# Edges on 128 partitions, and one addition per step in a graph kernel

**Profile.** The page is one execution under the profiler, slowest core; times in us unless marked ns, Lnnn a source line. Parts: engine busy times, 40 slices in busy tenths (PEclk is TensorE's granted clock), DMA queues, the critical chain, the costliest instruction groups (busy, mean ns, idle before and its releaser), DMA issues. The chain is left out here.

```text
span 18609.4 us, 200091 instructions
## 1 busy us (share of the span) xinstructions
PE 9655.5 (52%) x45592; PEld 8526.7 (46%) x45593; DVE 8013.3 (43%) x19346; ACT 2081.6 (11%) x4380; POOL 12768.7 (69%) x12625
## 2 busy tenths in 40 slices
PE   0471104888868233333787875777763333333333
PEld 0231104877743133332777775777763333333333
DVE  6997714555530133334555554333333222322222
ACT  0350000111136000000111111111110000000000
POOL 0577776777767777774767665666656777677775
PEclk9795555555579555555555555555555555555555
DMA  1470001111159211112111122111122111211111
GB/s 45 179 284 2 2 2 15 25 25 25 25 157 300 54 26 26 26 26 42 26 26 26 26 25 26 24 24 24 24 20 33 28 28 28 32 28 28 28 28 28
DMA packets 788971, 856.81 MB, mean 46 GB/s; under 512 B 330764, under 2 KB 618188, under 8 KB 788669
## 3 DMA queue, kind: packets, MB, share of 16 engines
q0 software_dynamic: 393440, 370.17, 13.0%
q1 hardware_dynamic: 395482, 486.09, 8.0%
HBM read 395.97 MB, written 457.57 MB: 46 GB/s over the span
## 5 line engine op out<-in xcount | busy, mean ns | idle before, releaser
L238 POOL DMA_INDIRECT prop_rows<-node_table,prop_index x3520 | 3321.7, 944 | 1294.5 <-issue 1113.0
L238 POOL DMA_INDIRECT typed_rows<-typed_table,typed_index x3520 | 3384.9, 962 | 1199.5 <-issue 1119.5
L326 PE MATMUL prop_sums<-prop_rows,prop_mask 128*128 128x64 f32 x7040 | 1614.9, 424 | 2990.1 <-DMA prop_rows<-node_table,prop_index 2959.8
L326 PEld LDWEIGHTS prop_sums<-prop_rows,prop_mask 128*128 128x128 f32 x7040 | 1534.6, 330 | 3070.4 <-issue 3070.4
L326 PE MATMUL typed_sums<-typed_msg,typed_mask 128*128 128x64 f32 x7040 | 1591.7, 419 | 2063.3 <-DVE typed_msg L382 1673.3
L326 PEld LDWEIGHTS typed_sums<-typed_msg,typed_mask 128*128 128x128 f32 x7040 | 1511.7, 326 | 2190.2 <-issue 2190.2
L1171 POOL DMA_INDIRECT order_b<-move_b_what,move_b_at x1700 | 2009.2, 1182 | 672.8 <-issue 517.0
L238 POOL DMA_INDIRECT attention_rows<-node_table,attention_index x1760 | 1766.5, 1004 | 920.8 <-issue 447.5
L238 POOL DMA_INDIRECT cosine_rows<-node_table,cosine_index x1760 | 1674.7, 952 | 930.4 <-issue 502.2
L352 DVE TENSOR_TENSOR prop_mask<-rec_a,prop_numbers 128x1024 f32<-128x1024 f32 x440 | 537.3, 1222 | 2729.7 <-PE prop_sums L326 2729.6
L326 PE MATMUL attention_sums<-attention_msg,attention_mask 128*128 128x65 f32 x3520 | 807.4, 421 | 639.5 <-DVE attention_msg L423 629.1
(11 more groups left out here) (280 smaller groups left out, 14494.8 us busy)
## 6 DMA issues: line engine op xcount, KB each, us to landing
typed_table<-y_buf SPq DMA_DIRECT2D x442, 448.0 KB, 3.9
typed_table<-spare SPq DMA_DIRECT2D x440, 448.0 KB, 3.0
typed_rows<-typed_table,typed_index POOLq DMA_INDIRECT x3520, 2.4
prop_rows<-node_table,prop_index POOLq DMA_INDIRECT x3520, 2.5
cosine_rows<-node_table,cosine_index POOLq DMA_INDIRECT x1760
attention_rows<-node_table,attention_index POOLq DMA_INDIRECT x1760, 2.5
order_b<-move_b_what,move_b_at POOLq DMA_INDIRECT x1700, 2.5
node_table<-tab SPq DMA_DIRECT2D x8, 1666.0 KB, 18.1
```

The lines of the kernel that those rows point to most:

```text
L238: pool.indirect_dma_start(rows[s.slot][:, j, :], None, table, bass.IndirectOffsetOnAxis(ap=index[s.slot][:, j:j + 1], axis=0),).then_inc(g ...
L326: mm = pe.matmul(sum_ap(s.slot, j), mask[s.slot][:, j, :], what, start=(j % per == 0), stop=(j % per == per - 1), skip_group_check=True)
```

**Old kernel.**

| | us |
|---|---|
| median of 3 runs | 18601.43 |
| lowest and highest | 18599.33, 18615.4 |
| the profiled execution's own time | 18611.24 |
| its span in the profile | 18609.4 |
| busy: PE, DVE, ACT, GpSimd (POOL) | 9655.5, 8013.3, 2081.6, 12768.7 |

**Computes.**

```python
N, D, E, R = 12500, 64, 212500, 65
h = relu(layernorm(x)); x = x + L0(h)   # two relational convolutions
h = relu(layernorm(x)); x = x + L1(h)   # cosine
h = relu(layernorm(x)); x = x + L2(h)   # attention
h = relu(layernorm(x)); x = x + L3(h)   # two propagations

def rgcn_conv(x, src, dst, edge_type, W_r, W_root, b):   # L0, with relu and a residual product
    seg = dst * R + edge_type
    agg = segment_sum(x[src], seg, N * R).reshape(N, R, D)
    cnt = segment_sum(ones(E), seg, N * R).reshape(N, R, 1)
    return einsum('nrd,rdk->nk', agg / maximum(cnt, 1), W_r) + x @ W_root + b

# L1: Wh = h @ W + b; the weight of an edge is adj * softplus(c0 * deg + c1) * (row != col)
#     times the cosine of Wh[row] and Wh[col]; positive and negative parts have own factors
prop = segment_sum((base * sim)[:, None] * Wh[col], row, N)
# L2: e = exp(leaky_relu(s_src[src] + s_dst[dst], 0.2))
h_prime = segment_sum(e[:, None] * h[dst], src, N) / segment_sum(e, src, N)[:, None]
# L3: h1 = propagate(h), h2 = propagate(h1), (h + h1 + h2) * 0.3 @ W.T + b
propagate = segment_sum(norm[:, None] * x[row], col, N)
```

**Patch.** Edges lie on 128 partitions with 1,664 columns in place of 125 with 1,700; the last partition holds 1,172 edges and 492 filled places, which go to spare rows behind the tables. Loads and the store of the records are divided at partition 112, and the last partition is apart. The records of order b are scattered 26 to a step in place of 25. Each block gets at least one tile, so that the 8 tiles of a step lie in at most 8 neighbouring blocks. PE first writes zeros over the PSUM region of the step (one bf16 matmul per bank), then adds each tile's result at the column that a register gives, the place of its block counted from the step's first. DVE adds the whole region, 8 neighbouring blocks, to `acc` in one instruction. The new rows of `tiles_a` and `tiles_b` that hold these columns are made in `scale_blocks`; `acc` is 7 blocks longer.

```diff
-EP = 125
-EC = E // EP
+EP = P
+EC = 1664
+EL = E - (EP - 1) * EC
+EPAD = EC - EL
...
-SC = 25
+SC = 26
...
+SPLIT = 512 - 4 * (D + 1)
+
+
+def load_regions(nc, row, g, aw):
+
+    _, values = nc.values_load_multi_w_load_instructions(
+        row[:, bass.ds(g * G, G)], engines=[ENG.PE], min_val=0, max_val=(G - 1) * aw + (SPLIT if aw > D else 0),
+        skip_runtime_bounds_check_because="blocks of one step differ by at most one from tile to tile")
+    return values
...
-        sums = [ps(f"sums{s}", [P, banks, 512]) for s in range(2)]
+        sums = [ps(f"sums{s}", [P, banks * 512]) for s in range(2)]
+        zeros = sb("zeros", [P, 512], BF16)
...
                 def sum_up(s):
+                    regions = load_regions(nc, region_row, s.g, aw)
                     pe.wait_ge(masked, s.g + 1)
                     if weighs:
                         pe.wait_ge(weighed, (s.g + 1) * KW)
                     elif kind == "plain":
                         pe.wait_ge(gathered[s.slot], (s.half + 1) * (16 * G))
 
-                    wait_positive(pe, added, (s.g - 1) * G)
+                    wait_positive(pe, added, s.g - 1)
+                    for k in range(banks):
+                        pe.matmul(sums[s.slot][:, k * 512:k * 512 + per * aw], zeros[:, 0:P], zeros[:, 0:per * aw],
+                                  start=True, stop=False, skip_group_check=True)
                     for j in range(G):
                         if kind == "count":
                             what = kinds[s.slot][:, j, :]
@@ -323,8 +338,8 @@
                             what = rows[s.slot][:, j, 0:aw]
                         else:
                             what = msg[s.slot][:, j, :]
-                        mm = pe.matmul(sum_ap(s.slot, j), mask[s.slot][:, j, :], what,
-                                       start=(j % per == 0), stop=(j % per == per - 1), skip_group_check=True)
+                        mm = pe.matmul(sums[s.slot][:, bass.ds(regions[j], aw)], mask[s.slot][:, j, :], what,
+                                       start=False, stop=(j == G - 1), skip_group_check=True)
                     mm.then_inc(summed, 1)
...
                 def add_sums(s):
-                    offsets = load_blocks(nc, ENG.DVE, acc_row, s.g)
+                    first, = load_blocks(nc, ENG.DVE, acc_row, s.g, n=1)
                     dve.wait_ge(summed, s.g + 1)
-                    for j in range(G):
-
-                        wait_positive(dve, added, s.g * G + j)
-                        to = acc[:, bass.ds(offsets[j], aw)]
-                        dve.tensor_tensor(to, to, sum_ap(s.slot, j), ALU.add).then_inc(added, 1)
+
+                    wait_positive(dve, added, s.g)
+                    to = acc[:, bass.ds(first, G * WIDE)].rearrange("p (h j w) -> p h j w", h=banks, w=WIDE)[:, :, :, 0:aw]
+                    of = sums[s.slot][:, :].rearrange("p (h x) -> p h x", h=banks)[:, :, 0:per * aw].rearrange(
+                        "p h (j w) -> p h j w", w=aw)
+                    dve.tensor_tensor(to, to, of, ALU.add).then_inc(added, 1)
...
+                sp.wait_ge(padded, 5)
                 for to, of in ((s_i, src), (d_i, dst), (t_i, etype), (w1, ew), (w2, ew2)):
-                    sp.dma_start(to[:, :], of.rearrange("(p c) -> p c", c=EC)).then_inc(loaded, 16)
+                    for a, b in ((0, 112), (112, last)):
+                        sp.dma_start(to[a:b, :], of[a * EC:b * EC].rearrange("(p c) -> p c", c=EC)).then_inc(loaded, 16)
+                    sp.dma_start(to[last:EP, 0:EL], of[last * EC:E].rearrange("(a c) -> a c", a=1)).then_inc(loaded, 16)
...
+                for to, value in ((s_i, NB * P), (d_i, NB * P), (t_i, 0), (w1, 0.0), (w2, 0.0)):
+                    dve.memset(to[EP - 32:EP, EL:EC], value).then_inc(padded, 1)
                 dve.memset(falls[:, :], 0.0).then_inc(done, n.up())
-                dve.wait_ge(loaded, 112)
+                dve.wait_ge(loaded, 16 * 18)
...
-def find_places(dve, c, t, key, place, k, turn):
+def find_places(dve, c, t, key, place, k, turn, past):
 
     dve.memset(place, 0.0).then_inc(k.sem, k.up())
+    k.wait(dve)
+
+    dve.tensor_scalar(place[EP - 32:EP, EL:EC], t["order"][EP - 32:EP, :], past[0], past[1], ALU.add, ALU.mult).then_inc(k.sem, k.up())
...
-def scale_blocks(dve, tiles_of, k):
+def scale_blocks(dve, t, tiles_of, k):
 
     k.wait(dve)
     dve.tensor_scalar(tiles_of[32:64, :], tiles_of[32:64, :], float(WIDE), None, ALU.mult).then_inc(k.sem, k.up())
+    first = t["first"][64:128, :]
+    dve.tensor_copy(first, tiles_of[64:128, :].rearrange("p (g j) -> p g j", j=G)[:, :, 0]).then_inc(k.sem, k.up())
+    k.wait(dve)
+    dve.tensor_tensor(tiles_of[64:128, :].rearrange("p (g j) -> p g j", j=G), tiles_of[64:128, :].rearrange("p (g j) -> p g j", j=G),
+                      first.unsqueeze(2).broadcast_to([64, NG, G]), ALU.subtract).then_inc(k.sem, k.up())
+    k.wait(dve)
+    past = t["past"]
+    dve.tensor_scalar(past[96:128, :], tiles_of[96:128, :], float(G // 2), float(SPLIT), ALU.is_ge, ALU.mult).then_inc(k.sem, k.up())
+    dve.tensor_scalar(tiles_of[64:96, :], tiles_of[64:96, :], float(D), None, ALU.mult).then_inc(k.sem, k.up())
+    k.wait(dve)
+    dve.scalar_tensor_tensor(out=tiles_of[96:128, :], in0=tiles_of[96:128, :], scalar=float(D + 1), in1=past[96:128, :],
+                             op0=ALU.mult, op1=ALU.add).then_inc(k.sem, k.up())
...
-                sp.dma_start(lin[0:E, :].rearrange("(p c) f -> p (c f)", c=EC),
-                             rec_a[0:EP, 0:EC, :].rearrange("p c f -> p (c f)")).then_inc(stored, 16)
+                last = EP - 1
+                for a, b in ((0, 112), (112, last)):
+                    sp.dma_start(lin[a * EC:b * EC, :].rearrange("(p c) f -> p (c f)", c=EC),
+                                 rec_a[a:b, 0:EC, :].rearrange("p c f -> p (c f)")).then_inc(stored, 16)
+                sp.dma_start(lin[last * EC:E, :].rearrange("(a c) f -> a (c f)", a=1),
+                             rec_a[last:EP, 0:EL, :].rearrange("p c f -> p (c f)")).then_inc(stored, 16)
...
-                dve.tensor_tensor(last[:, :], last[:, :], some[:, :], ALU.mult).then_inc(k.sem, k.up())
+                dve.tensor_scalar(last[:, :], last[:, :], 1.0, None, ALU.max).then_inc(k.sem, k.up())
...
-        acc = sb("acc", [P, NB * WIDE])
+        acc = sb("acc", [P, (NB + G - 1) * WIDE])
```

More of the change, by code:

```diff
@@ L140, in wait_positive, with load_blocks @@
     eng.wait_ge(sem, value)
-def load_blocks(nc, engine, row, g, width=WIDE):
+def load_blocks(nc, engine, row, g, width=WIDE, n=G):
     _, values = nc.values_load_multi_w_load_instructions(
-        row[:, bass.ds(g * G, G)], engines=[engine], min_val=0, max_val=(NB - 1) * width,
+        row[:, bass.ds(g * G, n)], engines=[engine], min_val=0, max_val=(NB - 1) * width,
         skip_runtime_bounds_check_because="the row is clipped to the last block when it is made")
     return values
+SPLIT = 512 - 4 * (D + 1)
[4 more added lines that the diff above has]
+    return values
 def edge_pass(nc, name, kind, c, rec, f_index, f_local, acc, aw, table=None, tw=0,
-              own=None, ow=0, own_row=None, acc_row=None, beside=None):
+              own=None, ow=0, own_row=None, acc_row=None, region_row=None, beside=None):
     gathers = kind != "count"
@@ L216, in field @@
             return rec[:, bass.ds(g * G, G), f]
-        def sum_ap(slot, j):
-            return sums[slot][:, j // per, (j % per) * aw:(j % per) * aw + aw]
         def found_ap(w):
@@ L335, in step @@
                         look_up(s.next())
+                pe.wait_ge(cleared, 2)
                 if looks:
@@ L445, in _ @@
                 dve.memset(acc[:, :], 0.0).then_inc(cleared, 1)
-                dve.wait_ge(cleared, 1)
+                dve.memset(zeros[:, :], 0.0).then_inc(cleared, 1)
+                dve.wait_ge(cleared, 2)
                 if kind != "attention":
@@ L765, in _ @@
             def _(sp):
+                sp.wait_ge(padded, 5)
                 for to, of in ((s_i, src), (d_i, dst), (t_i, etype), (w1, ew), (w2, ew2)):
-                    sp.dma_start(to[:, :], of.rearrange("(p c) -> p c", c=EC)).then_inc(loaded, 16)
+                    for a, b in ((0, 112), (112, last)):
+                        sp.dma_start(to[a:b, :], of[a * EC:b * EC].rearrange("(p c) -> p c", c=EC)).then_inc(loaded, 16)
+                    sp.dma_start(to[last:EP, 0:EL], of[last * EC:E].rearrange("(a c) -> a c", a=1)).then_inc(loaded, 16)
                 sp.dma_start(dc[:, :], cast_rows(deg_coeff.rearrange("(a d) -> a d", a=1), P)).then_inc(loaded, 16)
                 with nc.allow_non_contiguous_dma(reason="one value of each partition, once"):
-                    sp.dma_start(after[0:EP - 1, :], dst.rearrange("(p c) -> p c", c=EC)[1:EP, 0:1]).then_inc(loaded, 16)
+                    sp.dma_start(after[0:last - 1, :], dst[0:last * EC].rearrange("(p c) -> p c", c=EC)[1:last, 0:1]).then_inc(loaded, 16)
```

(54 more changed lines are left out.)

13 lines of the change are left out of this document (7 added, 6 removed).

**Outcome.** The kernel now needs 2.8% less time.

The changed kernel takes 18087.97 us (median of 4 runs, 18081.51 to 18098.67) against 18603.65 us for the kernel before on the same chip: 0.9722 of its time, 95% interval 0.9709 to 0.9736. The profiled execution has a span of 18079.7 us, 529.7 us less than before.

The account below looks back on a forecast made before the run. Record scatters, gathers and, in attention and cosine, PE's wait for the message were taken as limits. Attention -265, cosine +100, scatters -196 and -215, sorting and loads -40, region rows +12: about -600 us, to 18,010 us, range 17,900 to 18,430.

Parts of the forecast that it names:

- Scatters at the gathers' pace: Counting pass and second table: 128 partitions bring one scatter from 1.48 to 1.24 us, -196 and about -215 us; chance 0.6.
- the case that scatters stay dear: Both scatter stages: the cost per scatter stays, so only -53 us there and about -230 us for the whole kernel.
- The scatters beside the second table hidden behind its making: Second relational table: its 572 scatters are hidden behind the making of the table, about -215 us.
- Attention falls to the gathers' pace: Attention pass: one addition of about 0.7 us; the step falls to eight gathers, 10.4 us, -265 us over 220 steps.
- Cosine pays for the zeros: Cosine pass: a zeroing matmul of 0.45 us goes between message and sums in each step, +100 us.
- Typed and propagation passes stay: Both typed and both propagation passes go at the pace of the gathers and do not change, 0 us.
- Sorting, loads and region rows: Sorting on rows of 1,664 and evenly divided loads -40 us, new region rows +12 us.
- The strongest way to slower: Typed, cosine and attention passes: zeroing, region loads and sums add 2 us per step to PE's chain, about +1,100 us.

**Why the prediction was right, and where its steps were off.**

The time was 18088 us; 18,010 us with a range of 17,900 to 18,430 us had been forecast. The main cause of the gain is the price of one scatter, an indirect DMA by which GpSimd writes one record from each partition, over 128 partitions. GpSimd's scatters end both stages that they run in, and each costs 1.27 us from start to start in place of 1.48. Those two stages, the counting pass and the making of the second relational table, gained 164.4 and 233.4 us, 398 of the profile's 530 us. With scatters of 125 partitions in the changed kernel, and nothing else altered in that stage, the counting stage is 1622.4 us long and not 1396.1: 226 us hang on the last three partitions. The smaller number of scatters (1,664 for 1,700) is worth 36 x 1.48 = 53 us of the 398. The second cause is the single addition in the attention pass: with it alone, on 125 partitions, that stage went from 2670.9 to 2459.9 us.

That the total came within 78 us is in part luck. By stage the cosine pass came out 69 us better than forecast and the making of the second table 18 us, and the other stages together 162 us worse; these errors mostly cancelled.

**Scatters at the gathers' pace (forecast 1.24 us, -411 us in both stages; measured 1.27 us, -398 us).** The forecast gave this 0.6, since the trace before showed the difference between 125 and 128 partitions only together with that between a scatter and a gather; it named no cause. (Its sum for the case that scatters stay dear, about -230 us, comes to -246 us from its own terms.) The runs separate them: a scatter costs 932 ns over 112 partitions, 969 over 128, 983 over 120, 1,177 over 125 and 2,536 over 127. In the traces' packets the records of one scatter lie in 16 equal packets for 112 and 128 partitions, in 15 for 120, in 5 (of 400 bytes) for 125, and in one pair (1,024 and 1,008 bytes) for 127; a record has 16 bytes. The Trainium skill, in the page "DMA: Bandwidth & Descriptors", section "Why a DMA increments its semaphore by 16 and not by 1", says that a DMA takes as its number of engines the largest number up to 16 that divides the outermost dimension of both of its sides; it names an exception for some direct copies. By that rule 112 and 128 use 16 engines, 120 uses 15, 125 uses 5 and 127 uses 1, with 7, 8, 8, 25 and 127 partitions to an engine. The packets agree with it in all five cases, and the five measured costs rise in this order, not in that of the partition counts. The packets hold one thing more: beside those with records there are smaller ones, 11 of 100 bytes for 125 partitions and 15 pairs of 256 and 252 bytes for 127, which come out as one 4-byte piece, on every engine without records, for each record of an engine that has them. Counted so, a scatter has 112, 128, 128, 400 and 2,032 pieces. From 128 to 125 partitions GpSimd is busy 208 ns longer for 272 more pieces, from 125 to 127 it is 1,359 ns for 1,632 more, both about 0.8 ns for a piece (the 37 ns from 112 to 128 partitions are more than that); that GpSimd's time goes into making the pieces is an estimate from these figures.

**The scatters beside the second table hidden behind its making (forecast -215 us; measured -233.4 us).** The size was about right, the limit was not, so that the size fits is luck. The scatters still end this stage: the last of them starts 80 us after the last store of the table. The making itself had become shorter, its last store 654.6 us into the stage in place of 725.5. It is 653 to 657 us in all five kernels whose scatters there have 112, 120 or 128 partitions, and 726 and 758 us in the two with 125; the forecast had no term for this.

**Attention falls to the gathers' pace (forecast 10.4 us per step, -265 us; measured 10.69 us, -215.7 us).** Limit and mechanism were right, the size of the limit was not: a gather there costs 1,013 ns on average with 0.32 us of issue, 8 x 1.333 = 10.66 us, where 1.3 had been taken. (The forecast also has the step fall "by some 2.5 us"; its own limit allows 11.6 - 10.4 = 1.2 us, and the -265 us are 220 times that.) The median is 955 ns; some gathers beside the mask, such as one of 1.38 us that starts while DVE makes it, are longer. The Trainium skill, page "SBUF — State Buffer", section "SBUF: two separate sides", tells of one port pair that DVE and GpSimd lock for a whole instruction; a DVE instruction that reads two inputs from SBUF does so against a GpSimd instruction that reads SBUF. The mask reads both of its inputs from SBUF in this pass alone, and attention has the longest gathers of all passes, before (1,004 ns on average, the next 979) as after (1,013 and 985), which fits if a gather counts as such an instruction; no run here took the mask's inputs elsewhere.

**Cosine pays for the zeros (forecast +100 us; measured +30.6 us).** The step held in kind and was too large in size. With the zeros moved ahead of the wait for the message the stage fell from 2541.7 to 2419.9 us; its clock rose in that run too, so the 121.8 us are not the zeros' price alone. In a step of the changed kernel the sums start 0.40 us after the zeroing that the message releases, which is 88 us over 220 steps, near the 0.45 us forecast:

```profile
9905.95 0.61 PE L332 MATMUL cosine_sums<-cosine_zeros 128*128 128x512 bf16 x1 [1.97 <-DVE cosine_msg L425]
9906.35 3.51 PE L341 MATMUL cosine_sums<-cosine_msg,cosine_mask 128*128 128x64 f32 x16
```

The two halves of the change don't add up in this stage. The layout alone made it 16.2 us longer (2527.3 us), the one addition alone on 125 partitions 90.1 us (2601.2 us), both together 30.6 us. Part of the difference shows in small DVE instructions on the way to the message. In the changed kernel the first of them took 168 ns on average; with scatters of 125 and 112 partitions and all else the same, 311 ns:

```profile
L411 DVE TENSOR_SCALAR cosine_small<-cosine_prod 128x8 f32<-128x8 f32 x218 | 36.7, 168 | 0.0
```

```profile
L411 DVE TENSOR_SCALAR cosine_small<-cosine_prod 128x8 f32<-128x8 f32 x218 | 67.8, 311 | 0.0
```

In the cosine stretch DVE was busy 1119.6 us in the first and 1158.7 us in the second, PE 1897.2 and 1913.8 us: 39 + 17 us of the 62 us by which the two stages differ. With the one addition alone the instruction took 309 ns, with the layout alone 168 ns, and in the kernel before 173 ns beside gathers of 944 ns. So it is long only where the single addition and the 944 ns gathers come together. That how the gathers and these instructions fall against each other makes the difference is argued from this, not shown by a run of its own.

**Typed and propagation passes stay (forecast 0; measured +60.4 us).** This step missed. That they go at the gathers' pace was right, but that pace wasn't constant: the median gather went from 944 to 955 ns. Over the propagation passes that is 3,520 x 0.011 = 39 us, about the +34.8 us measured there. The layout by itself isn't enough for it: the gathers take 955 ns with the layout alone and 944 with the addition alone, but also 944 in the changed kernel once its scatters have 125 and 112 partitions.

**Sorting, loads and region rows (forecast -28 us; measured -7.2 us).** The region rows, which hold the column of each tile's sum, cost 14.8 us ahead of the first scatter, 12 forecast. The evenly divided loads cut DVE's wait for the edges from 35.7 to 20.3 us, less the 2.6 us for filling; layout and loads together gave -22 us (1400.0 to 1378.0 us), not the -40 us that had been taken without a row for it.

**The strongest way to slower**, 2 us more per step on PE's chain, did not come: in the timeline of an attention step only 0.41 us pass between the start of the zeroing and that of the sums, and PE starts the zeroing when the message is there; the loads of the columns stand ahead of that wait in the program. The +1,100 us given for this case don't come out of its terms either: 2 us on 220 steps are 440 us in each pass, 1,320 us in three of them and 1,760 us in all four.

**What to carry to other kernels.**

Look at the partition count of each small indirect DMA where GpSimd's issue sets the pace: 128 for 125, with the rest filled up, took GpSimd's busy time for one scatter from 1,182 to 972 ns, and 127 takes more than twice that of 125 (2,536 ns); 120 is nearly as good as 128. Measured here are scatters of 16-byte records only. When several small additions stand between a wait and the message that the next engine needs, fold them into one, and put what folding costs (here the zeros) ahead of the wait: that was worth a further 125 us here, with a rise of the granted clock in it. A pass that "stays at the gathers' pace" is only as steady as the price of one gather; 11 ns on 10,560 of them is 116 us of GpSimd time.

**What the runs showed of the hardware that was not expected.**

- An indirect scatter of 127 partitions keeps GpSimd busy for 2,536 ns and takes 5.5 us to landing; one of 128 takes 969 ns and 2.1 us. Over 125 partitions 5 packets of 400 bytes are enough for the 125 records of 16 bytes, and there are 11 more of 100 bytes each.
- The stores that run beside the scatters end later beside scatters of 125 partitions: the last store of the second table comes 726 and 758 us into its stage in the two kernels that have them, against 653 to 657 us in the five with 112, 120 or 128. The scatters' queue took 9.3% of the DMA engines' time in that stage before, 3.7% after; that this is the cause is not shown by a run of its own.
- The median gather is 955 ns in the three programs whose indirect DMAs all have 128 partitions and 944 ns in the four that have some others. The 14 gathers ahead of all scatters show it too, with medians of 953 ns against 944 to 946 ns, so it isn't left behind by the scatters that ran before. What makes it is open.
- With one short matmul per step moved out of PE's chain the granted clock in the cosine pass was 0.58 in place of 0.52, and the fp32 sums behind it were 11% shorter (360 for 403 ns). PE waited 466 us in all for the message there, and went into the sums with the zeros done ahead of that wait; why the clock rose isn't settled by these runs.
